# A recommendation tower on one core: layer 2 of the third tile behind the last Gram in place of dummy products, one turn inside layer 1, and layer 2 of the first tile ahead of a late turn

## The chip, the core and the metric

The kernel runs on one core of a Trainium2 chip. The metric is the device time of one execution in microseconds; less is better. Before the change it is 113.43 us, the median of three runs (113.14 to 113.64).

## What is computed

For each of 512 samples, 27 embedding rows of 128 numbers are looked up, one from each table. The products of all pairs of these rows (351 of them, the lower triangle of a 27 by 27 Gram matrix), with the 128 bottom features, go through three layers:

```
e = stack([tbl_f[ids[:, f]] for f in range(27)], axis=1)          # 512 x 27 x 128
x = einsum('bfd,bgd->bfg', e, e).reshape(512, 729)[:, TRIL_IDX]   # 512 x 351
h = concatenate([bottom, x, bottom], axis=1)                      # 512 x 607
h = maximum(h @ W_top1 + b_top1, 0)                               # 512 x 512
h = maximum(h @ W_top2 + b_top2, 0)                               # 512 x 256
y = h @ W_top3                                                    # 512 x 1
```

## The kernel before, in words

The samples are cut into four tiles (0 to 3) of 128. The tables are split in two kinds. The rows of 11 small ("hot") tables are found by products of the table with one-hot matrices on TensorE (`look_up`); they fill the first half of the program. The rows of 16 "cold" tables are fetched by 64 indirect DMAs, 16 for each tile, which GpSimd issues one after the other (L260, tile `rows`). Four such tables of one tile make a quad: quad i is tables 4(i mod 4) to 4(i mod 4)+3 of tile i // 4, so quads 8 to 11 belong to tile 2 and 12 to 15 to tile 3.

For each quad TensorE does a turn (`turn`, L316): four transposes from `rows` into one of two PSUM tiles, `turned0` and `turned1`, each waiting for its own gather. ScalarE (odd quads) or VectorE (even ones, from quad 8 on) copies them into `embed` (`take_quad`, L201). Of quad 15 the first two tables go to `turned1` and are copied by VectorE, the last two to `turned0`, behind VectorE's copy of quad 14, and are copied by ScalarE. When all quads of a tile are there, `grams` (L332) makes its Gram matrices, 64 products that show as 128 passes. VectorE and ScalarE copy the parts that are needed out of PSUM, 16 copies each for a tile (`take_over`, `take_under`, both through `copy_pairs`, L210).

Then come the layers. `layer1` makes four quarters m = 0 to 3 of the first layer: one product with the bottom features (`layer1_bottom`, L338) and four with the pairs (L358); VectorE does the ReLU of the even quarters (`relu1`, L488), ScalarE of the odd ones (L605). `layer2` (L369) makes two halves of four products; VectorE does the ReLU of the first half (`relu2`, L492) and ScalarE of the second (L609). `layer3` (L377) makes two products, one for each half, and ScalarE copies the result, y (`take_y`, L613). A product of two fp32 operands shows as two passes in the profile, and a transpose as one.

Each engine has its own list of this work, written out by hand at the end of its block, and does it in that order; semaphores join them. So an instruction that waits holds up everything that is listed behind it on its engine. The results of the layers share two PSUM banks, `mlp[:, 0, :]` and `mlp[:, 1, :]`. The list of TensorE ends with tile 3: its four products with the bottom features come ahead of the pairs, then `warm(10, ...)`, ten products of a zeroed tile whose result nobody reads (L269), then layers 1 to 3.

Of the kernel before, what the change touches and what calls it, by code (L numbers as in the profile page):

```python
# [11 lines left out]
P = 128  # L12
# [68 lines left out]
def build_dlrm(nc, ids_in, hot_ids_in, hot_in, cold_in, bottom_in, w_pairs_in, w_bot_in, w2_in, consts_in, ident_in, out):  # L81
    with ExitStack() as ctx:
# [42 lines left out]
        def h2_ps(m):  # L125
            return mlp[:, m, 2 * P:3 * P]

        y_ps = mlp[0:1, 1, 3 * P:4 * P]

        ids_loaded = sem("ids_loaded")  # L130
        consts_loaded = sem("consts_loaded")
# [72 lines left out]
        def copy_pairs(copy, t, quarters, over, lanes):  # L204
            for lane in lanes:
                split, under_col, over_col = LANES[lane]
                n, col = (S, over_col) if over else (split, under_col)
                for q in quarters:
                    own = gram[q * QUAD:q * QUAD + n, :].rearrange("i (g c) -> i c g", c=2 * QUAD)
                    last = copy(pairs[lane * QUAD:lane * QUAD + n, t % 2, :, q * QUAD:(q + 1) * QUAD],  # L210
                                own[:, q % 2 * S + col:q % 2 * S + col + JB, :])
            return last

        @block.sync
# [51 lines left out]
        def _(pe):  # L266
            def warm(n, where):
                for _ in range(n):
                    pe.matmul(where, cold[:, :], cold[:, :], start=True, stop=True)  # L269
# [33 lines left out]
            def turn(i):  # L303
                t, g = divmod(i, NG)
                if i >= 2:
                    if i - 2 in ACT_QUADS:
                        pe.wait_ge(quad_by_act, act_quads(i - 1))
                    else:
                        pe.wait_ge(quad_by_dve, dve_quads(i - 1))
                for k in range(FG):  # L310
                    c = g * FG + k
                    if i == LASTQ and k == FG // 2:
                        last.then_inc(quad_turned, 1)
                        pe.wait_ge(quad_by_dve, dve_quads(i))
                    pe.wait_ge(gathered[t % 2][c], (t // 2 + 1) * 16)
                    last = pe.transpose(turned_part(i, k), rows[:, t % 2, c, :], ident[:, :])  # L316
                last.then_inc(quad_turned, 1)

            def grams(t):
                pe.wait_ge(quad_by_act, act_quads((t + 1) * NG))  # L320
                if dve_quads((t + 1) * NG):
                    pe.wait_ge(quad_by_dve, dve_quads((t + 1) * NG))
                if t == 0:
                    pe.wait_ge(slots_zeroed, 1)
                    pe.wait_ge(found_taken, NH)
                else:
# [11 lines left out]
                pe.matmul(h1_ps(m), w_bottom[:, m * P:(m + 1) * P], bottomT[:, t * P:(t + 1) * P],  # L338
                          start=(m < 2), stop=False, skip_group_check=True)

            def layer1(t):
                for m in range(M1):
                    if m == 0:
                        pe.wait_ge(pairs_by_dve, t + 1)
                        pe.wait_ge(pairs_by_act, t + 1)
                        if t > 0:
                            pe.wait_ge(h2_by_dve, t)
                    elif m == 1:
                        if t > 0:
                            pe.wait_ge(y_ready, t)  # L350
                    elif m == 2:
                        pe.wait_ge(h1_by_dve, 2 * t + 1)
                    else:
                        pe.wait_ge(h1_by_act, 2 * t + 1)
                    if 0 < t < TILES - 1:
                        layer1_bottom(t, m)
                    for j in range(JB):
                        last = pe.matmul(h1_ps(m), w_pairs[:, j, m * P:(m + 1) * P], pairs[:, t % 2, j, :],  # L358
                                         start=False, stop=(j == JB - 1), skip_group_check=True)
                    last.then_inc(h1_summed, 1)  # L360

            def layer2(t):
                for m in range(M2):
                    for k in range(M1):
                        if m == 0 and k == 0:
                            pe.wait_ge(h1_by_dve, 2 * t + 2)
                        if m == 0 and k == 3:
                            pe.wait_ge(h1_by_act, 2 * t + 2)
                        last = pe.matmul(h2_ps(m), w2[:, k, m * P:(m + 1) * P], h1[:, k, :],  # L369
                                         start=(k == 0), stop=(k == M1 - 1))  # L370
                    last.then_inc(h2_summed, 1)

            def layer3(t):
                pe.wait_ge(h2_by_dve, t + 1)
                pe.wait_ge(h2_by_act, t + 1)
                for k in range(M2):
                    last = pe.matmul(y_ps, w3[:, k:k + 1], h2[:, k, :], start=(k == 0), stop=(k == M2 - 1))  # L377
                last.then_inc(y_summed, 1)

            pe.wait_ge(cold_set, 1)  # L380
# [33 lines left out]
                layer1_bottom(0, m)  # L414
            turn(10)
            layer1(0)
            turn(11)
            pe.wait_ge(w2_loaded, 16)
            layer2(0)
            grams(2)  # L420
            layer3(0)
            layer1(1)
            turn(12)
            layer2(1)
            turn(13)
            layer3(1)
            layer1(2)
            turn(14)
            turn(15)
            layer2(2)  # L430
            grams(3)
            layer3(2)
            pe.wait_ge(h2_by_dve, 3)
            pe.wait_ge(y_ready, 3)
            for m in range(M1):
                layer1_bottom(3, m)
            warm(10, turned[0][:, 0, :])
            layer1(3)
            layer2(3)
            layer3(3)  # L440
# [2 lines left out]
        def _(dve):  # L443
# [83 lines left out]
            relu2(1)  # L527
            take_quad(12)
            relu1(2, 0)
            relu1(2, 2)  # L530
            take_quad(14)
            take_quad(15)
            relu2(2)
            take_over(3, (0, 1))
            take_over(3, (2, 3))
            take_under(3, (0, 1))
            take_under(3, (2, 3))
# [5 lines left out]
        def _(act):  # L543
# [66 lines left out]

            def take_y(t):
                act.wait_ge(y_summed, t + 1)
                act.copy(y[0:1, t * P:(t + 1) * P], y_ps).then_inc(y_ready, 1)  # L613

            n = len(HOT[0][0])
            act.dma_start(consts[:, :], consts_in).then_inc(consts_loaded, 16)
# [45 lines left out]
            take_under(1, (0, 1))  # L662
            take_under(1, (2, 3))
            relu1(0, 3)
            take_quad(11)
            relu2(0)
            take_over(2, (0, 1))
            take_y(0)
            take_over(2, (2, 3))
            relu1(1, 1)  # L670
            take_under(2, (0, 1))
# [5 lines left out]
            relu1(2, 1)  # L677
            relu1(2, 3)
            take_quad(15)
            relu2(2)  # L680
            take_over(3, (0, 1))
            take_y(2)
            take_over(3, (2, 3))
            take_under(3, (0, 1))
            take_under(3, (2, 3))
            relu1(3, 1)
            relu1(3, 3)
# [53 lines left out]
```

## Time and profile before

| | |
|---|---|
| median of three runs | 113.43 us (113.14 to 113.64) |
| the profiled execution's own time | 114.12 us |
| its span, from first to last instruction | 112.1 us |
| busy: TensorE, VectorE, ScalarE, GpSimd | 104.6, 70.4, 63.5, 67.0 us |
| mean granted clock of TensorE | 0.998 |
| gathers (L260) | 64, 1.04 us each on GpSimd |
| dummy products at the end (L269) | 10, in 20 passes |

The span is what the views below divide up; the execution's own time is 2 us more, which lies outside of the first and last instruction. A busy share says little where an engine waits for others, so the views to read are the chain of waits (for each moment, the work that the end of the program waited for) and the timeline around its turning points. In the timeline a row merges like instructions in a row, and the brackets give the idle time before it and what ended it.

### The profile page before, as it was taken

The numbers are of one execution on the slowest core, as the hardware profiler recorded it, in microseconds if no ns is written. First come the engines' busy times: TensorE is split into PE (matmuls) and PEld (weight loads), VectorE is DVE, ScalarE is ACT, GpSimd is POOL, SyncE is SP. The second block draws the span as 40 slices with busy tenths as digits, with TensorE's granted clock in tenths as the row PEclk, the third lists the DMA queues.
The fourth block names the chain that finished last, engine by engine and source line by source line (L and its number), as shares of the span: only waits on it lengthen the run. The fifth ranks groups of instructions, "written<-read, shape, count | busy, mean of one in ns | idle before, by whom it ended". The sixth has DMA issues, their size and how long they took to land.

```text
span 112.1 us, 2666 instructions
## 1 busy us (share of the span) xinstructions
PE 104.6 (93%) x1096; PEld 94.1 (84%) x1096; DVE 70.4 (63%) x142; ACT 63.5 (57%) x128; POOL 67.0 (60%) x68
## 2 busy tenths in 40 slices
PE   6997899999999999998999999699999979969992
PEld 6983788888888888998999999598997979959980
DVE  5399999999999999910098046921793142078120
ACT  4259497996997990983096255711784112077111
POOL 0787777777788777877777777777777600000000
PEclk9999999999999999999999999999999999999999
DMA  2998999988769912121221122112211200000000
GB/s 40 345 257 316 335 390 382 331 319 299 214 185 392 392 64 53 50 50 47 64 59 47 53 57 64 48 47 60 63 47 47 61 15 0 6 0 0 0 0 1
DMA packets 5661, 14.57 MB, mean 130 GB/s; under 512 B 1681, under 2 KB 1937, under 8 KB 5522
## 3 DMA queue, kind: packets, MB, share of 16 engines
q1 hardware_dynamic: 3314, 10.06, 25.0%
q0 software_dynamic: 2048, 4.20, 13.5%
q10 hardware_dynamic: 288, 0.15, 0.7%
q8 instruction: 8, 0.13, 0.5%
q14 instruction: 3, 0.02, 0.1%
HBM read 14.41 MB, written 0.00 MB: 129 GB/s over the span
## 4 chain that ended last, share of the span: by engine, by line
POOL 45%; PE 31%; issue 14%; DMA 5%; ACT 2%; DVE 1%
POOL rows L260 45%; PE mlp L358 10%; PE gram L332 7%; PE mlp L369 6%; DMA rows<-in_cold,ids 4%; PE mlp L338 3%; PE turned L269 2%; PE turned L316 2%; DMA ids<-in_ids 2%; PE mlp L377 2%; ACT pairs L210 1%; DVE embed L201 1%; ACT distance L613 0%; ACT h L609 0%
## 5 line engine op out<-in xcount | busy, mean ns | idle before, releaser
L260 POOL DMA_INDIRECT rows<-in_cold,ids x64 | 66.8, 1044 | 21.7 <-issue 19.2
L298 PE MATMUL gram<-onehot,hi 128*128 128x512 f32 (+1 forms) x96 | 35.5, 378 | 1.0 <-ACT onehot L587 1.0
L298 PE MATMUL gram<-onehot,lo 128*128 128x512 f32 (+1 forms) x96 | 34.6, 368 | 0.0
L210 DVE COPY pairs<-gram 30x128 f32<-30x128 f32 (+4 forms) x64 | 18.1, 283 | 21.9 <-PE gram L332 16.4
L466 DVE TENSOR_SCALAR onehot<-hot_ids,consts 128x1024 fp32r<-128x1024 int16 (+1 forms) x45 | 29.9, 720 | 1.9 <-DMA hot_ids<-in_hot_ids 1.9
L210 ACT COPY pairs<-gram 30x128 f32<-30x128 f32 (+4 forms) x64 | 16.5, 258 | 14.8 <-PE gram L332 10.4
L298 PEld LDWEIGHTS gram<-onehot,hi 128*128 128x128 f32 x96 | 18.1, 188 | 5.0 <-ACT onehot L587 1.9
L298 PEld LDWEIGHTS gram<-onehot,lo 128*128 128x128 f32 x96 | 18.1, 189 | 2.8
L550 ACT CAST hi<-raw 128x1024 fp32r<-128x1024 f32 (+2 forms) x12 | 12.5, 1047 | 7.1 <-DMA raw<-in_hot 4.9
L332 PE MATMUL gram<-embed 128*64 128x60 f32 x512 | 15.8, 222 | 0.3 <-ACT embed L566 0.3
L332 PEld LDWEIGHTS gram<-embed 128*64 128x64 f32 x512 | 15.3, 138 | 1.0 <-issue 0.7
L358 PE MATMUL mlp<-pairs,w_pairs 128*128 128x128 f32 x128 | 16.0, 276 | 0.0
L358 PEld LDWEIGHTS mlp<-pairs,w_pairs 128*128 128x128 f32 x128 | 15.1, 192 | 0.2 <-DVE pairs L210 0.2
L450 DVE TENSOR_TENSOR lo<-raw,hi 128x1024 fp32r<-128x1024 f32 (+2 forms) x12 | 14.5, 1211 | 0.0
L316 PE MATMUL turned<-ident,rows 128*128 128x128 f32 x64 | 9.7, 274 | 1.5 <-DMA rows<-in_cold,ids 1.0
L316 PEld LDWEIGHTS turned<-ident,rows 128*128 128x128 f32 x64 | 7.6, 140 | 2.7 <-DMA rows<-in_cold,ids 1.2
L559 ACT COPY embed<-gram 128x1024 f32<-128x1024 f32 (+1 forms) x7 | 7.7, 1132 | 3.2 <-PE gram L298 3.2
L488 DVE TENSOR_SCALAR h<-mlp,consts 128x128 f32<-128x128 f32 x8 | 2.8, 351 | 8.9 <-PE mlp L358 8.9
L605 ACT ACTIVATE h<-mlp,consts 128x128 f32<-128x128 f32 x8 | 2.9, 367 | 9.5 <-PE mlp L358 9.4
L201 ACT COPY embed<-turned 128x512 f32<-128x512 f32 (+1 forms) x12 | 7.1, 596 | 1.8 <-PE turned L316 1.8
L369 PE MATMUL mlp<-h,w 128*128 128x128 f32 x64 | 7.9, 276 | 0.0
L369 PEld LDWEIGHTS mlp<-h,w 128*128 128x128 f32 x64 | 7.5, 192 | 0.0
(29 smaller groups left out, 73.9 us busy)
## 6 DMA issues: line engine op xcount, KB each, us to landing
raw<-in_hot SPq DMA_DIRECT2D x6, 512.0 KB, 5.4
raw<-in_hot SPq DMA_DIRECT2D x4, 640.0 KB, 4.6
hot_ids<-in_hot_ids SPq DMA_DIRECT2D x5, 256.0 KB, 6.5
rows<-in_cold,ids POOLq DMA_INDIRECT x64, 3.0
w_pairs<-in_w_pairs SPq DMA_DIRECT2D x1, 1024.0 KB, 7.1
raw<-in_hot SPq DMA_DIRECT2D x2, 256.0 KB, 3.9
w_bot<-in_w_bot SPq DMA_DIRECT2D x1, 512.0 KB, 6.8
w<-in_w SPq DMA_DIRECT2D x1, 512.0 KB, 8.0
```

What stands on the lines that cost most here:

```text
L201: return copy(embed[:, t * P:(t + 1) * P, a + k0:a + k1], turned[(i + (k0 > 0)) % 2][:, k0:k1, :].rearrange("d f s -> d s f"))
L210: last = copy(pairs[lane * QUAD:lane * QUAD + n, t % 2, :, q * QUAD:(q + 1) * QUAD], own[:, q % 2 * S + col:q % 2 * S + col + JB, :])
L260: pool.indirect_dma_start(out=rows[:, t % 2, c, :], out_offset=None, in_=cold_in[c], in_offset=bass.IndirectOffsetOnAxis(ap=ids[:, t * len ...
L298: last = pe.matmul(found[:, f, :], part[:, c % HILO, at:at + D], onehot[:, (KT_AT[h] + kt) % ONE, f, s0:s1], start=(kt == 0 and part is hi ...
L316: last = pe.transpose(turned_part(i, k), rows[:, t % 2, c, :], ident[:, :])
L332: last = pe.matmul(gram[q * QUAD:(q + 2) * QUAD, g * 2 * QUAD:g * 2 * QUAD + 2 * S], embed[:, at:at + 2, :].rearrange("d s f -> d (s f)"), ...
L358: last = pe.matmul(h1_ps(m), w_pairs[:, j, m * P:(m + 1) * P], pairs[:, t % 2, j, :], start=False, stop=(j == JB - 1), skip_group_check=True)
L369: last = pe.matmul(h2_ps(m), w2[:, k, m * P:(m + 1) * P], h1[:, k, :], start=(k == 0), stop=(k == M1 - 1))
L450: dve.tensor_tensor(lo[:, c % HILO, 0:n], raw[:, c % RAW, 0:n], hi[:, c % HILO, 0:n], ALU.subtract).then_inc(lo_ready, 1)
L466: dve.tensor_scalar(onehot[:, u % ONE, 0:n, :], hot_ids[:, a:a + n, :], consts[:, row:row + 1], None, ALU.is_equal).then_inc(onehot_by_dve, 1)
L550: act.copy(hi[:, c % HILO, 0:n], raw[:, c % RAW, 0:n]).then_inc(hi_ready, 1)
L559: last = act.copy(embed[:, :, slots[0]:slots[0] + n], gram[:, (h % 2 * 2 + k) * B:(h % 2 * 2 + k + n) * B].rearrange("d (f s) -> d s f", f=n))
```

## The change

It reorders the lists of TensorE, VectorE and ScalarE in three places, and takes the dummy products out.

Tile 0: layer 2 of tile 0 goes ahead of the turn of quad 11, and its layer 3 ahead of the Gram of tile 2. ScalarE follows: its ReLU of h2 goes ahead of the copy of quad 11, and the copy of y ahead of the pair copies.

Tile 2, layer 1: the turn of quad 14 goes between the quarters 1 and 2 of layer 1, and VectorE copies it between its two ReLUs.

Tile 2, layer 2: it goes behind the Gram of tile 3, with layer 3 behind it, and the ten dummy products are gone. VectorE does the ReLU of h2 between its first and second set of pair copies, ScalarE does it behind the second, and copies y behind the third.

Besides, y of tile 3 goes to the other PSUM bank, and the first product of its layer 3 waits for VectorE's half of h2 alone.

```
-        y_ps = mlp[0:1, 1, 3 * P:4 * P]
+        def y_ps(t):
+            return mlp[0:1, int(t < TILES - 1), 3 * P:4 * P]
@@ TensorE
-            def layer1(t):
-                for m in range(M1):
+            def layer1(t, ms=range(M1)):
+                for m in ms:
...
             def layer3(t):
                 pe.wait_ge(h2_by_dve, t + 1)
-                pe.wait_ge(h2_by_act, t + 1)
+                if t < TILES - 1:
+                    pe.wait_ge(h2_by_act, t + 1)
                 for k in range(M2):
-                    last = pe.matmul(y_ps, w3[:, k:k + 1], h2[:, k, :], start=(k == 0), stop=(k == M2 - 1))
+                    if t == TILES - 1 and k == 1:
+                        pe.wait_ge(h2_by_act, t + 1)
+                    last = pe.matmul(y_ps(t), w3[:, k:k + 1], h2[:, k, :], start=(k == 0), stop=(k == M2 - 1))
                 last.then_inc(y_summed, 1)
...
             layer1(0)
-            turn(11)
             pe.wait_ge(w2_loaded, 16)
             layer2(0)
+            turn(11)
+            layer3(0)
             grams(2)
-            layer3(0)
             layer1(1)
             turn(12)
             layer2(1)
             turn(13)
             layer3(1)
-            layer1(2)
+            layer1(2, (0, 1))
             turn(14)
+            layer1(2, (2, 3))
             turn(15)
+            grams(3)
             layer2(2)
-            grams(3)
             layer3(2)
-            pe.wait_ge(h2_by_dve, 3)
             pe.wait_ge(y_ready, 3)
             for m in range(M1):
                 layer1_bottom(3, m)
-            warm(10, turned[0][:, 0, :])
             layer1(3)
@@ VectorE
             relu1(2, 0)
+            take_quad(14)
             relu1(2, 2)
-            take_quad(14)
             take_quad(15)
+            take_over(3, (0, 1))
             relu2(2)
-            take_over(3, (0, 1))
             take_over(3, (2, 3))
@@ ScalarE
             relu1(0, 3)
+            relu2(0)
             take_quad(11)
-            relu2(0)
+            take_y(0)
             take_over(2, (0, 1))
-            take_y(0)
             take_over(2, (2, 3))
...
             take_quad(15)
+            take_over(3, (0, 1))
+            take_over(3, (2, 3))
             relu2(2)
-            take_over(3, (0, 1))
+            take_under(3, (0, 1))
             take_y(2)
-            take_over(3, (2, 3))
-            take_under(3, (0, 1))
             take_under(3, (2, 3))
```

Lines of the changed kernel are one to four higher than those of before. The first place is TensorE between layer 1 of tile 0 and layer 1 of tile 1. Before:

```order
L316 MATMUL turned1<-ident,rows 128x128 [waits gathered0_12,quad_by_act]
L316 MATMUL turned1<-ident,rows 128x128 [waits gathered0_13]
L316 MATMUL turned1<-ident,rows 128x128 [waits gathered0_14]
L316 MATMUL turned1<-ident,rows 128x128 [waits gathered0_15]
L369 MATMUL mlp<-h1,w2 128x128 [waits h1_by_dve,w2_loaded]
L369 MATMUL mlp<-h1,w2 128x128 x2
L369 MATMUL mlp<-h1,w2 128x128 [waits h1_by_act]
L369 MATMUL mlp<-h1,w2 128x128 x4
L332 MATMUL gram<-embed 64x60 [waits pairs_by_dve,pairs_by_act,quad_by_dve,quad_by_act]
L332 MATMUL gram<-embed 64x60 x63
L377 MATMUL mlp<-h2,consts 1x128 [waits h2_by_act,h2_by_dve]
L377 MATMUL mlp<-h2,consts 1x128
```

and now:

```order
L370 MATMUL mlp<-h1,w2 128x128 [waits h1_by_dve,w2_loaded]
L370 MATMUL mlp<-h1,w2 128x128 x2
L370 MATMUL mlp<-h1,w2 128x128 [waits h1_by_act]
L370 MATMUL mlp<-h1,w2 128x128 x4
L317 MATMUL turned1<-ident,rows 128x128 [waits gathered0_12,quad_by_act]
L317 MATMUL turned1<-ident,rows 128x128 [waits gathered0_13]
L317 MATMUL turned1<-ident,rows 128x128 [waits gathered0_14]
L317 MATMUL turned1<-ident,rows 128x128 [waits gathered0_15]
L381 MATMUL mlp<-h2,consts 1x128 [waits h2_by_act,h2_by_dve]
L381 MATMUL mlp<-h2,consts 1x128
L333 MATMUL gram<-embed 64x60 [waits pairs_by_dve,pairs_by_act,quad_by_dve,quad_by_act]
L333 MATMUL gram<-embed 64x60 x63
```

The turn of quad 11 (`gathered0_12` to `gathered0_15`) moved from ahead of layer 2 to behind it, and layer 3 from behind the Gram to ahead of it.

The second place is TensorE from the turn of quad 15 to layer 3 of tile 2. Before:

```order
L316 MATMUL turned1<-ident,rows 128x128 [waits gathered1_12,quad_by_act]
L316 MATMUL turned1<-ident,rows 128x128 [waits gathered1_13]
L316 MATMUL turned0<-ident,rows 128x128 [waits gathered1_14,quad_by_dve]
L316 MATMUL turned0<-ident,rows 128x128 [waits gathered1_15]
L369 MATMUL mlp<-h1,w2 128x128 [waits h1_by_dve]
L369 MATMUL mlp<-h1,w2 128x128 x2
L369 MATMUL mlp<-h1,w2 128x128 [waits h1_by_act]
L369 MATMUL mlp<-h1,w2 128x128 x4
L332 MATMUL gram<-embed 64x60 [waits pairs_by_dve,pairs_by_act,quad_by_dve,quad_by_act]
L332 MATMUL gram<-embed 64x60 x63
L377 MATMUL mlp<-h2,consts 1x128 [waits h2_by_act,h2_by_dve]
```

and now:

```order
L317 MATMUL turned1<-ident,rows 128x128 [waits gathered1_12,quad_by_act]
L317 MATMUL turned1<-ident,rows 128x128 [waits gathered1_13]
L317 MATMUL turned0<-ident,rows 128x128 [waits gathered1_14,quad_by_dve]
L317 MATMUL turned0<-ident,rows 128x128 [waits gathered1_15]
L333 MATMUL gram<-embed 64x60 [waits pairs_by_dve,pairs_by_act,quad_by_dve,quad_by_act]
L333 MATMUL gram<-embed 64x60 x63
L370 MATMUL mlp<-h1,w2 128x128 [waits h1_by_dve]
L370 MATMUL mlp<-h1,w2 128x128 x2
L370 MATMUL mlp<-h1,w2 128x128 [waits h1_by_act]
L370 MATMUL mlp<-h1,w2 128x128 x4
L381 MATMUL mlp<-h2,consts 1x128 [waits h2_by_act,h2_by_dve]
```

The Gram now stands right behind the turn, and layer 2 between the Gram and layer 3. The turn's wait for VectorE's copy of quad 14 (`quad_by_dve`) is as it was; what moved is when that copy is made.

The third place is ScalarE, from its copy of quad 15 to the last pair copies. Before:

```order
L201 COPY embed<-turned0 128x128x2 [waits quad_turned]
L609 ACTIVATE h2<-mlp,consts 128x128 [waits h2_summed]
L210 COPY pairs<-gram 30x4x32 [waits h1_summed,gram_ready]
L210 COPY pairs<-gram 30x4x32 x3
L613 COPY distance<-mlp 1x128 [waits y_summed]
L210 COPY pairs<-gram 30x4x32 x4
L210 COPY pairs<-gram 13x4x32 [waits over_by_act]
```

and now:

```order
L202 COPY embed<-turned0 128x128x2 [waits quad_turned]
L211 COPY pairs<-gram 30x4x32 [waits h1_summed,gram_ready]
L211 COPY pairs<-gram 30x4x32 x7
L612 ACTIVATE h2<-mlp,consts 128x128 [waits h2_summed]
L211 COPY pairs<-gram 13x4x32 [waits over_by_act]
L211 COPY pairs<-gram 13x4x32
L211 COPY pairs<-gram 11x4x32 x2
L616 COPY distance<-mlp 1x128 [waits y_summed]
```

The ReLU of h2 (L612) moved from ahead of the pair copies to behind eight of them, and the copy of y (L616) from behind four to behind twelve; four follow it.

## Rows read from the trace of the kernel before

**Rows 1.** The page: TensorE's busy time, and its granted clock in 40 slices.

```profile
PE 104.6 (93%) x1096; PEld 94.1 (84%) x1096; DVE 70.4 (63%) x142; ACT 63.5 (57%) x128; POOL 67.0 (60%) x68
PEclk9999999999999999999999999999999999999999
```

**Rows 2.** The chain of waits at tile 0: start us, us, what.

```profile
68.04 3.94 DMA rows<-in_cold,ids
...
74.14 3.88 PE gram L332 x128
78.02 0.53 PE mlp L377 x4
```

**Rows 3.** The chain of waits from the turn of quad 14 to layer 3 of tile 3.

```profile
91.24 0.45 PE turned L316 x4
...
91.72 0.70 DVE embed L201
...
92.47 0.44 PE turned L316 x2
92.90 1.79 PE mlp L369 x16
94.69 3.90 PE gram L332 x128
...
101.24 2.23 PE turned L269 x20
103.47 3.81 PE mlp L358 x32
...
109.15 0.38 ACT h L609
...
109.67 0.61 PE mlp L377 x4
```

**Rows 4.** The timeline around Gram 3: start us, us, engine, line, operation, [idle before <- releaser].

```profile
92.94 0.38 ACT L201 COPY embed<-turned 128x256 f32<-128x256 f32 x1 [1.29 <-PE turned L316]
...
98.62 4.76 DVE L210 COPY pairs<-gram 30x128 f32<-30x128 f32 x16 [4.43 <-PE gram L332]
99.71 0.25 ACT L613 COPY distance<-mlp 1x128 f32<-1x128 f32 x1
99.99 3.23 ACT L210 COPY pairs<-gram 30x128 f32<-30x128 f32 x12
...
100.11 1.13 PE L338 MATMUL mlp<-bottomT,w_bot 128*128 128x128 f32 x8 [1.01 <-ACT distance L613]
```

**Rows 5.** The timeline around layer 2 of tile 0 and Gram 2.

```profile
70.86 0.35 DVE L488 TENSOR_SCALAR h<-mlp,consts 128x128 f32<-128x128 f32 x1
...
71.54 0.37 ACT L605 ACTIVATE h<-mlp,consts 128x128 f32<-128x128 f32 x1
...
72.02 0.33 PE L316 MATMUL turned<-ident,rows 128*128 128x128 f32 x1 [0.97 <-DMA rows<-in_cold,ids]
...
72.39 0.62 ACT L201 COPY embed<-turned 128x512 f32<-128x512 f32 x1 [0.48 <-PE turned L316]
...
78.07 1.07 ACT L210 COPY pairs<-gram 30x128 f32<-30x128 f32 x4 [3.52 <-issue]
```

**Rows 6.** Gathers: landing in 60:112; the last two and their landing; queue 8 in 69:70.

```profile
DMA to landing us min/median/max: 2.4/2.5/3.9
...
L260 POOL DMA_INDIRECT rows<-in_cold,ids x2: 940/942/944, 86.8 to 88.0; - x2
...
DMA to landing us min/median/max: 2.4/2.9/3.4
...
q8 instruction: 1, 0.02, 5.5%
```

**Rows 7.** The clock: the last 1.1 us by windows (clock ahead of DMA), the first dummy products.

```profile
111.00:112.10 1.10, 0.00 (x0) 0.00 (x0) 0.00 (x0) 0.00 (x0) 0.00 (x0) 0.85 0.01 2
...
1.06 5.71 PE L269 MATMUL gram<-cold 128*128 128x128 f32 x28 [1.06 <-DVE cold L494]
```

More of the change, by code:

```diff
@@ L126, in h2_ps, with y_ps @@
             return mlp[:, m, 2 * P:3 * P]
-        y_ps = mlp[0:1, 1, 3 * P:4 * P]
+        def y_ps(t):
+            return mlp[0:1, int(t < TILES - 1), 3 * P:4 * P]
         ids_loaded = sem("ids_loaded")
@@ L210, in copy_pairs @@
                     last = copy(pairs[lane * QUAD:lane * QUAD + n, t % 2, :, q * QUAD:(q + 1) * QUAD],
-                                own[:, q % 2 * S + col:q % 2 * S + col + JB, :])
+                                own[:, q % 2 * S + col:q % 2 * S + col + JB])
             return last
@@ L339, in layer1_bottom, with layer1 @@
                           start=(m < 2), stop=False, skip_group_check=True)
-            def layer1(t):
-                for m in range(M1):
+            def layer1(t, ms=range(M1)):
+                for m in ms:
                     if m == 0:
@@ L374, in layer3 @@
                 pe.wait_ge(h2_by_dve, t + 1)
-                pe.wait_ge(h2_by_act, t + 1)
+                if t < TILES - 1:
+                    pe.wait_ge(h2_by_act, t + 1)
                 for k in range(M2):
-                    last = pe.matmul(y_ps, w3[:, k:k + 1], h2[:, k, :], start=(k == 0), stop=(k == M2 - 1))
+                    if t == TILES - 1 and k == 1:
+                        pe.wait_ge(h2_by_act, t + 1)
+                    last = pe.matmul(y_ps(t), w3[:, k:k + 1], h2[:, k, :], start=(k == 0), stop=(k == M2 - 1))
                 last.then_inc(y_summed, 1)
@@ L416, in _ @@
             layer1(0)
-            turn(11)
             pe.wait_ge(w2_loaded, 16)
             layer2(0)
+            turn(11)
+            layer3(0)
             grams(2)
-            layer3(0)
             layer1(1)
@@ L426, in _ @@
             layer3(1)
-            layer1(2)
+            layer1(2, (0, 1))
             turn(14)
+            layer1(2, (2, 3))
             turn(15)
+            grams(3)
             layer2(2)
-            grams(3)
             layer3(2)
-            pe.wait_ge(h2_by_dve, 3)
             pe.wait_ge(y_ready, 3)
@@ L436, in _ @@
                 layer1_bottom(3, m)
-            warm(10, turned[0][:, 0, :])
             layer1(3)
@@ L529, in _ @@
             relu1(2, 0)
+            take_quad(14)
             relu1(2, 2)
-            take_quad(14)
             take_quad(15)
+            take_over(3, (0, 1))
             relu2(2)
-            take_over(3, (0, 1))
             take_over(3, (2, 3))
@@ L612, in take_y @@
                 act.wait_ge(y_summed, t + 1)
-                act.copy(y[0:1, t * P:(t + 1) * P], y_ps).then_inc(y_ready, 1)
+                act.copy(y[0:1, t * P:(t + 1) * P], y_ps(t)).then_inc(y_ready, 1)
             n = len(HOT[0][0])
@@ L664, in _ @@
             relu1(0, 3)
+            relu2(0)
             take_quad(11)
-            relu2(0)
+            take_y(0)
             take_over(2, (0, 1))
-            take_y(0)
             take_over(2, (2, 3))
@@ L679, in _ @@
             take_quad(15)
+            take_over(3, (0, 1))
+            take_over(3, (2, 3))
             relu2(2)
-            take_over(3, (0, 1))
+            take_under(3, (0, 1))
             take_y(2)
-            take_over(3, (2, 3))
-            take_under(3, (0, 1))
             take_under(3, (2, 3))
```

## The prediction

> **What bounds the kernel now.** I read the page's shares first, then the chain of waits, then the timeline around two places of that chain, then the gathers' landings, and last the clock. TensorE is busy for 104.6 of 112.1 us at the full clock [rows 1], so time can only come out of its stream, or out of its few stops. The chain shows which. Until 68.04 it is GpSimd's stream of 64 gathers; then the last gather of quad 11 takes 3.94 us to land and from there on nearly everything is TensorE [rows 2, 3]. The reader is to see three things. At tile 0, TensorE waits for that landing, and layer 2 of tile 0 (1.79 us) stands behind it and ahead of Gram 2. At tile 3, the transposes of quad 15 wait for VectorE's copy of quad 14 (0.70 us), and then layer 2 of tile 2 stands ahead of Gram 3, though Gram 3 needs nothing of it [rows 3]. After Gram 3, which ends at 98.59, TensorE waits for the pair copies of VectorE (16 in 4.76 us) and ScalarE (12 of its 16 in 3.23 us [rows 4], four in 1.07 [rows 5]), and fills this time with 20 passes of dummy products, 2.23 us [rows 3]. A product of two fp32 operands shows as two passes.
>
> Whatever runs on TensorE behind Gram 3 lies beside those copies, so up to about 2.4 us of useful work can be moved there free of charge. That is what decides this change.
>
> **Part 1, tile 0: layer 2 ahead of turn 11, layer 3 ahead of Gram 2.** Layer 2 can't start at once when layer 1 is done: ScalarE's ReLU of the last quarter starts at 71.54 and takes 0.37, since pair copies are queued ahead of it [rows 5]. ScalarE's end reaches TensorE 0.14 later (109.15 + 0.38, then 109.67 [rows 3]). So product k=3 starts at 72.05. Ten passes of 0.112 (1.79 / 16 [rows 3]) and 0.16 to fill from rest end at 73.33. Four transposes take 0.44 to 73.77; ScalarE's copy of quad 11, 0.04 later, takes 0.62 [rows 5] to 74.43; plus 0.14, Gram 2 starts at 74.57. ScalarE's ReLU of h2 (0.37) fits in beside the turn, and layer 3 (0.5) beside the copy. Gram 2 takes 3.88, 3.95 from rest, to 78.52. Before, Gram 2 started at 74.14, behind layer 2, ended at 78.02, and layer 3 took 0.53 more: layer 1 of tile 1 starts at 78.55 [rows 2]. **Term a: 0.03 less**, nothing. The late landing is hidden now, but the copy of quad 11, which layer 2 used to hide, is in the open. From 78.5 to the second place only TensorE's own stream binds: the ReLUs between have 0.3 us of slack or more, and ScalarE's copy of y moved ahead of the pair copies is ready long before layer 1 of tile 1 asks for it.
>
> **Part 2, quad 14 inside layer 1 of tile 2.** The four transposes cost the same 0.45 wherever they stand. VectorE's copy of quad 14 now lies beside the last two quarters of layer 1 (2.2 us), so the stop between 91.69 and 92.47 goes [rows 3]. **Term b: 0.78 less.** The ReLU behind that copy on VectorE comes up to 0.7 late; only layer 2 of tile 2 reads it, over 5 us later. Late next would be the gathers: layer 1 ends at 91.21, and after quad 14's 0.44 the fourth transpose of quad 15 starts at about 91.98. The last gather is issued at 88.0 and the last two take 2.4 and 3.4 [rows 6], so it is there by 91.4. With the slowest landing of the stretch, 3.9, it would be there at 91.9: still in time. The change moves nothing past GpSimd's or SyncE's queue; GpSimd waits only for turns that were done before 62.
>
> **Part 3, layer 2 of tile 2 behind Gram 3.** **Term c: 1.79 less** [rows 3]. But layer 2 also covered ScalarE's copy of the second half of quad 15. Now Gram 3 waits 0.04 + 0.38 [rows 4] + 0.14, and 0.05 to fill from rest. The fill is an estimate; the most it can be is 0.22, since two transposes from rest took 0.44 where four in a stream took 0.45 [rows 3]. **Term d: 0.61 more.** ScalarE's ReLU of the last quarter of tile 2 stands ahead of that copy and ends some 0.03 before it; if that cover fails it costs up to 0.1. With a to d, Gram 3 ends 1.99 earlier, at 96.60; call that G.
>
> **Part 4, the wait behind Gram 3.** VectorE now does the ReLU of h2 among its pair copies: 0.35 [rows 5] and a start of 0.03. **Term e: 0.38 more**: layer 1 of tile 3 starts at G + 5.26, not G + 4.88 (103.47 - 98.59). TensorE's side is nearly as long: layer 2 to G + 1.8; ScalarE has eight pair copies (2.14), the ReLU (0.37), four copies (1.06) and y (0.25), to G + 3.91; 0.15 to TensorE (100.11, y having ended at 99.96 before), and the four products with the bottom features, 1.13 [rows 4], to G + 5.19. So 0.07 of slack: behind ScalarE's wait for layer 3 stand its last four pair copies, and behind TensorE's wait for y the bottom products. The dummy products (2.23) lay beside the copies and are worth nothing either way, as long as the clock stays.
>
> **Part 5, layer 3 of tile 3.** Its first product no longer waits for ScalarE. Four passes took 0.61; two from rest take about 0.44 [rows 3], two in a stream 0.22. **Term f: 0.20 less** (0.17 to 0.39).
>
> Sum: -0.03 - 0.78 - 1.79 + 0.61 + 0.38 - 0.20 = **-1.81 us**. The profiled execution's own time is 114.12; its span would go from 112.1 to 110.3. The median of the three runs is 113.43, 0.69 lower, and I take the change from it: **111.6 us**. A measurement of this kernel can tell about 0.5% from no change, 0.57 us.
>
> **Rival 1: the landing of 68.04 is late in the profiled run only.** The median landing is 2.5, and this one took 3.94 [rows 2, 6]. On time, it would be there at 70.6 and layer 2 of tile 0 would be bound by ScalarE's ReLU before as well: Gram 2 at 73.33, layer 1 of tile 1 at 77.74, and the new order, still 78.52, loses 0.78 there. The gain is 1.81 - 0.81 = 1.00: 112.4. For it speaks that the median is 0.69 below the profiled run. Against it: an instruction packet (queue 8) is carried in 69 to 70 [rows 6], and TensorE's program is the same up to there, so the fetch should come at the same place each time. The Trainium skill (DMA: Bandwidth & Descriptors, Queues, rings and completion order) says that a DMA engine takes turns between its queues a whole packet at a time; by that rule the landing is late in every run and the gain is 1.81, else 1.00. I lean to the first, since two stretches with late landings hold such a packet.
>
> **Rival 2, slower: the clock falls.** Where the dummies were, TensorE now has two stops: from G + 1.8 to G + 2.7 (it waits for ScalarE's ReLU) and from about G + 3.1 to G + 4.06 (it waits for y). Before, the clock was granted in full [rows 1] through two stops: 0.97 ahead of 72.02 and 1.01 ahead of 100.11 [rows 4, 5]. But it fell to its 1.2 GHz level by the end: 0.85 over 111.0 to 112.1 [rows 7], after the four passes of layer 3, which themselves followed a stop of 0.5, and 1.5 us of rest. The price from rows: the same dummy products took 5.71 for 28 passes at the start [rows 7], 0.204 each, against 0.112 later (2.23 / 20 [rows 3]); the profile grants 1.00 there too, so I take it as a bound. Layers 1 to 3 of tile 3 have 52 passes, at 0.08 to 0.09 more each 4.2 us or more: 111.6 + 4.2 = 115.8. From 22 slow passes on (1.81 / 0.084) the kernel is slower than before. Against it: neither new stop is longer than the ones that left the clock alone. The Trainium skill (TensorE: Matmul & The Clock Gate, HAM oscillation) says that rests between bursts of products bring the half-rate clock back. By it, this is the case to fear; the two stops in the trace with the clock at 1.00 speak against it for rests this short.
>
> **Rival 3: the copies slow down.** Layer 2's results now go to PSUM while both engines read Gram 3 there. ScalarE's four copies beside layer 1's products took 1.07 [rows 5], and its twelve behind Gram 3 3.23 [rows 4], the same for each, so I expect no loss; 10% on 16 copies would be 0.48, giving 112.1, and only 38% would cancel the gain (113.4).
>
> **How the numbers follow.** The forecast's mechanism with every cover in place: 0.64, own range 111.1 to 112.2 (f at its best and fills of nothing below; fills at 0.22 and ScalarE's slack gone above). Rival 1: 0.21. Rival 2: 0.07, of which 0.05 ends slower. Rival 3 or another cover lost: 0.08, half of it within 0.5% of before. The range from 111.0 to 112.9 takes in the first two and most of the third, and leaves out some 0.15. Faster by over 0.5% (below 112.86): 0.64 + 0.21 + 0.03 = 0.88; within 0.5%: 0.06; slower: 0.06.
>
> **What the profile after would show.** Right: layer 2 of tile 0 begins before turn 11, with a stop of about 0.4 for ScalarE in it; no stop of 0.8 between quads 14 and 15; Gram 3 starts near 92.6 and ends near 96.6; layer 1 of tile 3 starts near 101.9, 5.2 to 5.3 behind Gram 3, released by VectorE; PEclk 1.00 to the end; layer 3's last two passes alone behind ScalarE. Wrong would be: layer 1 of tile 1 starting later than before, a gather as what ends the wait of turn 15, passes of layer 1 of tile 3 at over 0.15 us, or bottom products that end behind the last pair copy.

## The result, and the profile after

| | before | changed |
|---|---|---|
| median | 113.18 us (112.83 to 113.64, 5 runs) | 111.82 us (111.35 to 112.05, 5 runs) |
| ratio | | 0.9866, 95% interval 0.9824 to 0.9908 |
| profiled execution: own time, span | 114.12, 112.1 | 111.82, 110.0 |

The kernel is faster by 1.36 us, 1.3%; a second set of six runs of it gave 111.86 and a ratio of 0.9855 (0.9802 to 0.9909). The forecast was 111.6, in a range of 111.0 to 112.9. The time came 0.2 us above it, and that it came so near is in part luck: the forecast started from a median of 113.43 before, which five runs put at 113.18. The gain was forecast as 1.81 and measured as 1.36. Every run carries its mean granted clock; the ratios leave out runs that the clock or another disturbance made over 1.5% longer than the fastest, and where such runs matter they are listed below.

From the page of the changed kernel, engine shares and granted clock, which answer to [rows 1]:

```profile
PE 102.7 (93%) x1076; PEld 91.7 (83%) x1076; DVE 70.5 (64%) x142; ACT 63.7 (58%) x128; POOL 67.1 (61%) x68
PEclk9999999999999999999999999999999999999999
```

TensorE has 20 passes less, the dummies. Its busy time fell by 1.9 us, where they took 2.23 [rows 3].

The timeline of the changed kernel at tile 0, which answers to [rows 5]:

```profile
66.92 3.74 PE L359 MATMUL mlp<-pairs,w_pairs 128*128 128x128 f32 x32
...
71.29 2.02 PE L370 MATMUL mlp<-h,w 128*128 128x128 f32 x16 [0.63 <-DVE h L491]
71.48 0.37 ACT L608 ACTIVATE h<-mlp,consts 128x128 f32<-128x128 f32 x1
...
73.15 0.60 PE L317 MATMUL turned<-ident,rows 128*128 128x128 f32 x4
...
73.78 0.59 ACT L202 COPY embed<-turned 128x512 f32<-128x512 f32 x1
...
73.86 0.60 PE L381 MATMUL mlp<-h,consts 128*1 128x128 f32 x4
...
74.43 3.95 PE L333 MATMUL gram<-embed 128*64 128x60 f32 x128
...
78.30 0.49 PE L339 MATMUL mlp<-bottomT,w_bot 128*128 128x128 f32 x2
```

Layer 2 now starts at 71.29, behind VectorE's ReLU, ahead of the turn (73.15). Gram 2 waits for ScalarE's copy of quad 11 and starts at 74.43 (before, in the same view: 74.08). Layer 3 stands ahead of it, so layer 1 of tile 1 follows at once, at 78.30 (before: 78.48).

The chain of waits from the turn of quad 15 to the end, which answers to [rows 3]:

```profile
91.50 0.45 PE turned L317 x4
91.96 0.02 issue
91.98 0.38 ACT embed L202
92.36 0.04 issue
92.40 3.97 PE gram L333 x128
...
101.60 3.84 PE mlp L359 x32
105.44 1.85 PE mlp L370 x16
107.29 0.02 issue
107.31 0.38 ACT h L612
107.69 0.04 issue
107.73 0.39 PE mlp L381 x2
```

The four transposes of quad 15 run through in 0.45; Gram 3 stands right behind them and the copy, and ends at 96.38 (before: 98.59). Between it and 101.60 the chain is VectorE's copies. What lies beside them is in the timeline, which answers to [rows 4]:

```profile
96.28 2.05 PE L370 MATMUL mlp<-h,w 128*128 128x128 f32 x16
96.40 2.17 ACT L211 COPY pairs<-gram 30x128 f32<-30x128 f32 x8 [4.05 <-PE gram L333]
...
97.60 0.35 DVE L495 TENSOR_SCALAR h<-mlp,consts 128x128 f32<-128x128 f32 x1
97.98 3.56 DVE L211 COPY pairs<-gram 30x128 f32<-30x128 f32 x12
98.59 0.37 ACT L612 ACTIVATE h<-mlp,consts 128x128 f32<-128x128 f32 x1
...
99.10 0.60 PE L381 MATMUL mlp<-h,consts 128*1 128x128 f32 x4 [0.77 <-ACT h L612]
100.07 0.26 ACT L616 COPY distance<-mlp 1x128 f32<-1x128 f32 x1
...
100.38 1.16 PE L339 MATMUL mlp<-bottomT,w_bot 128*128 128x128 f32 x8 [0.68 <-ACT distance L616]
101.60 3.84 PE L359 MATMUL mlp<-pairs,w_pairs 128*128 128x128 f32 x32
```

All of layer 2 is hidden (96.28 to 98.33), then TensorE has two stops, 0.77 and 0.68. The bottom products end at 101.54 and the last pair copy of VectorE at the same time. That does not make their slack nothing, since a product starts before the one ahead of it has ended; the run with the copy of y one place later, below, measures it.

### The profile page after: what moved, and what is told of

Its sections match the earlier page's. It is cut to its first block, busy times and chain, and to the rows that moved or that the text cites. A ratio compares the mean times of both kernels' runs of the same rounds, so it can differ in the third digit from the quotient of the medians.

```text
span 110.0 us, 2624 instructions
## 1 busy us (share of the span) xinstructions
PE 102.7 (93%) x1076; PEld 91.7 (83%) x1076; DVE 70.5 (64%) x142; ACT 63.7 (58%) x128; POOL 67.1 (61%) x68
## 4 chain that ended last, share of the span: by engine, by line
PE 72%; DVE 10%; DMA 9%; ACT 4%; issue 2%; ACTq 0%; DVEq 0%
PE gram L299 27%; PE gram L333 14%; PE mlp L359 11%; DVE pairs L211 6%; PE turned L317 6%; DMA raw<-in_hot 5%; PE mlp L370 5%; PE mlp L299 5%; DMA hot_ids<-in_hot_ids 3%; PE mlp L339 3%; DVE onehot L469 2%; PE mlp L381 1%; DVE lo L453 1%; ACT onehot L590 1%; ACT embed L562 1%
## 5 line engine op out<-in xcount | busy, mean ns | idle before, releaser
L359 PE MATMUL mlp<-pairs,w_pairs 128*128 128x128 f32 x128 | 16.0, 276 | 0.1
L359 PEld LDWEIGHTS mlp<-pairs,w_pairs 128*128 128x128 f32 x128 | 15.1, 192 | 0.3 <-DVE pairs L211 0.3
L590 ACT ACTIVATE onehot<-distance,consts 128x1024 fp32r<-128x1024 f32 (+1 forms) x7 | 7.2, 1033 | 0.2
L585 ACT ACTIVATE distance<-hot_ids,consts 128x1024 f32<-128x1024 int16 (+1 forms) x7 | 7.3, 1039 | 0.0
```

Source lines behind the costliest of these rows:

```text
L590: act.activation(onehot[:, u % ONE, 0:n, :], distance[:, 0:n, :], ACT.Relu, bias=consts[:, C_ONE:C_ONE + 1], scale=-1.0).then_inc(onehot_b ...
```

## The experiments

The profiled executions differ by 2.15 us up to the last copy (110.30 against 108.15), the medians by 1.36. The question was where the rest is. **Theory A**: part 1 (tile 0) is worth nothing, and the landing of 68.04 is late in every run. **Theory B**, which is rival 1: the landing is on time in most or part of the runs, and there part 1 costs up to 0.8. Beside it stood the clock, rival 2. Each part was made alone, and part 1 undone.

**Part 1 alone**, on the kernel before:

```
 TensorE:  layer1(0)  -turn(11)  layer2(0)  +turn(11)  +layer3(0)  grams(2)  -layer3(0)
 ScalarE:  relu1(0, 3)  +relu2(0)  take_quad(11)  -relu2(0)  +take_y(0)  take_over(2, (0, 1))  -take_y(0)
```

> The kernel before with part 1 alone (tile 0: layer 2 ahead of turn 11, layer 3 ahead of Gram 2). Theory A (the last gather of quad 11 is late in every run): no change, 0.0 us. Theory B (it is mostly on time, so that layer 2 no longer hides the copy of quad 11 and nothing is won): 0.6 to 0.8 us slower than before, a ratio near 1.006. Its own profile should show Gram 2 starting near 74.4 whatever the landing.

Measured: ratio 1.0034 (0.9999 to 1.0069), so some 0.4 us slower, with an interval that just reaches no change; the medians of all runs, 113.95 and 113.45, are 0.5 apart. That is between theory A and what theory B gives for a run with the gather on time. Gram 2 starts at 74.46 in its profile and layer 1 of tile 1 at 78.33, as in the changed kernel.

**Part 1 undone**, on the changed kernel, in two sets of six runs:

```
 TensorE:  layer1(0)  +turn(11)  layer2(0)  -turn(11)  -layer3(0)  grams(2)  +layer3(0)
 ScalarE:  relu1(0, 3)  -relu2(0)  take_quad(11)  +relu2(0)  -take_y(0)  take_over(2, (0, 1))  +take_y(0)
```

> The changed kernel with part 1 undone. Theory A: the same as the changed kernel, 1.4 to 1.8 us below before. Theory B: 0.6 to 0.8 us faster than the changed kernel, 2.0 to 2.2 below before, a ratio near 0.981. Its profile should show layer 1 of tile 1 starting at 77.7 if the gather is on time and at 78.5 if it is late.

> The changed kernel with part 1 undone, once more, now beside the changed kernel itself. If part 1 costs what it did alone (0.34%, 0.4 us; 0.78 us when the gather is on time, nothing when it is late), it is 0.3 to 0.7 us faster than the changed kernel in runs with a full clock. Some runs may show a clock of 0.985, as two of six did.

Measured: ratios 0.9823 (0.975 to 0.9895) and 0.9811 (0.9753 to 0.987). Two of the first set's six runs had a clock of 0.985 and took 113.33 and 114.67. In the second set the changed kernel ran on the same chip: 111.86 against 111.26, 0.6 us apart, though the two intervals overlap. The timeline of the first set's profile, TensorE at tile 0:

```profile
67.12 3.74 PE L359 MATMUL mlp<-pairs,w_pairs 128*128 128x128 f32 x32
...
70.69 0.68 PE L317 MATMUL turned<-ident,rows 128*128 128x128 f32 x4
...
71.48 2.02 PE L370 MATMUL mlp<-h,w 128*128 128x128 f32 x16
...
73.44 3.95 PE L333 MATMUL gram<-embed 128*64 128x60 f32 x128
77.31 0.60 PE L381 MATMUL mlp<-h,consts 128*1 128x128 f32 x4
...
77.84 0.49 PE L339 MATMUL mlp<-bottomT,w_bot 128*128 128x128 f32 x2
```

and of the second set's:

```profile
66.75 3.74 PE L359 MATMUL mlp<-pairs,w_pairs 128*128 128x128 f32 x32
70.32 0.49 PE L317 MATMUL turned<-ident,rows 128*128 128x128 f32 x3
71.56 0.33 PE L317 MATMUL turned<-ident,rows 128*128 128x128 f32 x1 [0.75 <-DMA rows<-in_cold,ids]
71.73 1.96 PE L370 MATMUL mlp<-h,w 128*128 128x128 f32 x16
73.62 3.95 PE L333 MATMUL gram<-embed 128*64 128x60 f32 x128
77.50 0.60 PE L381 MATMUL mlp<-h,consts 128*1 128x128 f32 x4
78.02 0.49 PE L339 MATMUL mlp<-bottomT,w_bot 128*128 128x128 f32 x2
```

In the first the gather is on time: the turn runs through, and layer 2 waits for VectorE's ReLU alone. In the second the landing took 3.4 and TensorE stopped for 0.75. The programs do not reach tile 0 at the same moment, so the ruler is the time from the start of layer 1 of tile 0 (L359 or L358, x32) to that of layer 1 of tile 1 (L339 or L338):

| order at tile 0 | landing of the gather, us | from layer 1 of tile 0 to layer 1 of tile 1 |
|---|---|---|
| old, on time (4 profiles) | 2.5 to 2.6 | 10.72 in each |
| old, late (4 profiles) | 3.4, 3.9, 3.1, 4.0 | 11.27, 11.49, 11.50, 12.34 |
| new (5 profiles) | 3.2 in one, on time in four | 11.37 or 11.38 in each |
| third order, below (1 profile) | on time | 11.16 |

So the landing differs between two runs of one kernel, and theory A falls. The new order costs 0.66 us where the gather is on time, and wins 0.1 to 1.0 where it is late enough; at 3.4 it still loses 0.1. A landing is counted from the issue of its gather, which does not stand at the same place in every run, so 3.1 could end later than 3.4 here. Theory B holds with a mixture.

What goes with a late landing shows in the DMA queues. From 68 to the turn's end, in the first set's profile and in the second set's (packets, MB, share of 16 engines; queue 0 carries the gathers, queue 8 instructions):

```profile
q0 software_dynamic: 75, 0.13, 17.7%
```

```profile
q0 software_dynamic: 96, 0.20, 21.5%
q8 instruction: 1, 0.02, 2.1%
```

and from 72 to 73 in the first set's:

```profile
q8 instruction: 1, 0.02, 7.9%
```

Where the landing is late, an instruction packet stands among the gather's; where it is on time, that packet comes only at 72 to 73. There it meets another gather: in the first set's profile the one issued at 71.0, which belongs to tile 3, took 3.9 to land. Over all 14 profiles, every gather issued from 66 on whose landing can be read and took 2.95 or more (37 of them) had an instruction packet start 0.4 to 2.2 behind its issue.

**Part 2 alone**, on the kernel before:

```
 TensorE:  -layer1(2)  +layer1(2, (0, 1))  turn(14)  +layer1(2, (2, 3))  turn(15)
 VectorE:  relu1(2, 0)  +take_quad(14)  relu1(2, 2)  -take_quad(14)  take_quad(15)
```

> The kernel before with part 2 alone (turn of quad 14 and its copy inside layer 1 of tile 2). Both theories: the stop between the turns of quads 14 and 15 goes and the kernel is 0.78 us faster, a ratio near 0.993. If the gathers end that wait instead, under 0.3 us.

Measured: ratio 0.994 (0.991 to 0.9971), 0.68 us. In its profile layer 1 of tile 3 starts at 102.77 where before it started at 103.44, with tile 1 at 78.60 against 78.48: 0.79 less. Its gather of quad 11 was late as well: the last transpose stopped 0.97 for it and started at 72.14. One of its twelve runs had a clock of 0.985 and took 114.94.

**Part 3 alone**, on the kernel before:

```
 TensorE:  -layer2(2)  grams(3)  +layer2(2)  layer3(2)  -pe.wait_ge(h2_by_dve, 3)  ...  -warm(10, ...)
 VectorE:  -relu2(2)  take_over(3, (0, 1))  +relu2(2)
 ScalarE:  -relu2(2)  take_over(3, (0, 1))  -take_y(2)  take_over(3, (2, 3))  +relu2(2)  take_under(3, (0, 1))  +take_y(2)
```

> The kernel before with part 3 alone (layer 2 of tile 2 behind Gram 3, no dummy products, and the lists of VectorE and ScalarE that go with it). By the terms c, d and e: 1.79 - 0.61 - 0.38 = 0.80 us faster; a bit more (up to 0.9) if the ReLU ahead of the copy of quad 15 is hidden better with the stop still there. If the clock falls without the dummies: slower than before, passes of layer 1 of tile 3 at over 0.15 us.

Measured: ratio 0.9891 (0.983 to 0.9951), 1.23 us, with an interval that reaches to the expected 0.80; the medians of all runs, 112.57 and 113.45, are 0.88 apart. One of its eight runs had a clock of 0.982 and took 114.49. The profile is the better ruler, though it is of a long run (113.99): from the third transpose of quad 15 to layer 1 of tile 3 it is 93.39 to 103.49 = 10.10 us, before 92.47 to 103.44 = 10.97, so 0.87. The same profile has the longest stop for a gather of all:

```profile
72.95 0.33 PE L316 MATMUL turned<-ident,rows 128*128 128x128 f32 x1 [1.82 <-DMA rows<-in_cold,ids]
```

**The dummy products taken out of the kernel before**, nothing moved (`-warm(10, turned[0][:, 0, :])`):

> The kernel before without the ten dummy products, so that TensorE rests from the bottom products to layer 1 of tile 3, 2.2 us, with a stop of 1.0 us shortly before. If the dummies are worth nothing (the forecast): no change, within 0.2 us, clock 1.00 to the end of layer 3. If they hold the clock (rival 2): passes of layer 1 of tile 3 at over 0.15 us and up to 4 us slower, in some runs or in all.

Measured: six runs. Two have a clock of 0.999 and 1.000 and took 113.26 both, as before (113.23). Four have a clock of 0.969 to 0.984 and took 115.31, 115.68, 116.17 and 116.92. So both expectations came true, each in its own runs: the dummies cost nothing, and without them the clock falls in four of six. It never fell in the kernel before: 54 runs, the lowest 0.998. The stops of TensorE there are 1.01 and 2.18, with the bottom products between them.

**A longer rest**: the same, with the copy of y behind all of ScalarE's pair copies (`-take_y(2)` behind the first four copies, `+take_y(2)` behind the last):

> The kernel before without the dummy products and with the copy of y of tile 2 behind all of ScalarE's pair copies, so that TensorE rests 4 us between layer 3 of tile 2 and the four bottom products. By the order alone (clock full): layer 1 of tile 3 starts 1.0 us later than before, 114.3. If rest is what takes the clock: nearly every run shows a granted clock of 0.97 to 0.985, passes of layer 1 of tile 3 take 0.18 to 0.21 us in place of 0.12, and the time is 116 to 118.

Measured: five of six runs have a clock of 0.970 to 0.985 and took 115.09 to 116.80, where 116 to 118 was expected; the sixth took 568 us at a full clock, for a reason that nothing here shows, and is left out. Here the profile catches the fall. The windows of it (length, busy times of TensorE, its weight load, VectorE, ScalarE, GpSimd, then granted clock, DMA share and GB/s):

```profile
98.00:100.00 2.00, 0.20 (x2) 0.00 (x0) 1.89 (x7) 1.89 (x8) 0.00 (x0) 1.00 0.00 0
100.00:102.00 2.00, 0.00 (x0) 0.00 (x0) 1.89 (x8) 1.92 (x8) 0.00 (x0) 0.66 0.00 0
102.00:104.00 2.00, 1.53 (x7) 1.57 (x8) 0.47 (x2) 0.30 (x2) 0.00 (x0) 0.50 0.00 0
104.00:106.00 2.00, 2.00 (x11) 2.00 (x11) 0.00 (x0) 0.00 (x0) 0.00 (x0) 0.50 0.00 0
106.00:108.00 2.00, 2.00 (x14) 2.00 (x13) 0.35 (x1) 0.20 (x1) 0.00 (x0) 0.63 0.00 0
108.00:110.00 2.00, 2.00 (x20) 2.00 (x19) 0.35 (x1) 0.54 (x2) 0.00 (x0) 1.00 0.00 0
```

and its timeline:

```profile
102.47 2.05 PE L338 MATMUL mlp<-bottomT,w_bot 128*128 128x128 f32 x8 [4.26 <-ACT distance L612]
...
104.31 5.25 PE L358 MATMUL mlp<-pairs,w_pairs 128*128 128x128 f32 x32
```

TensorE rests for 4.26. The clock falls from 2.4 to 1.2 GHz within that rest, stays there through the bottom products (2.05 in place of 1.13 [rows 4]) and most of layer 1 (5.25 in place of 3.81 [rows 3]), and is full again before layer 2. Price of one fall: 0.9 + 1.4 = 2.3 us. The passes begun in 104 to 106 number 11, 0.18 each, against 20 in 108 to 110, 0.10 each.

**The copy of y one place later**, on the changed kernel (`-take_y(2)` ahead of `take_under(3, (2, 3))`, `+take_y(2)` behind it):

> The changed kernel with the copy of y of tile 2 behind ScalarE's last four pair copies in place of ahead of them. TensorE's four bottom products then start 1.07 us later and end behind the pair copies: by the slack of 0.05 to 0.07 worked out ahead, layer 1 of tile 3 starts 1.0 us later and the kernel is 1.0 us slower than the changed one. If the slack were larger, the loss is smaller by as much.

Measured: ratio 0.9958 (0.9918 to 0.9998), so 0.0092 over the changed kernel, 1.0 us, with intervals that leave 0.6 either way. The profile says 0.76. The stop ahead of the bottom products grew:

```profile
102.01 1.16 PE L339 MATMUL mlp<-bottomT,w_bot 128*128 128x128 f32 x8 [1.76 <-ACT distance L616]
```

From the start of layer 2 of tile 2 they start 5.18 later (96.83 to 102.01), in the changed kernel 4.10 (96.28 to 100.38), so 1.08 was added. From there to the last copy of y it is 12.63 (to 109.46) against 11.87 (to 108.15), so 0.76 was lost: the slack is 0.32 and not 0.07. The forecast had layer 1 start when the bottom products end, 1.13 behind their start. In this run layer 1 starts 0.99 behind it (at 103.00) and, in the same stream, takes 3.74 in place of 3.84.

This kernel did something more: six of its twelve runs have a clock of 0.985 and took 114.15 to 114.94, where the other six took 112.08 to 113.09.

**Layer 3's early half undone**, on the changed kernel (both products wait for both halves of h2):

> The changed kernel with the early half of layer 3 undone: both products of the last layer 3 wait for both halves of h2, as before the change (y of tile 3 stays in the other bank). By term f: 0.17 to 0.22 us slower than the changed kernel. If the early half is worth nothing: the same.

Measured: ratio 0.9922 (0.9886 to 0.9958), some 0.6 us over the changed kernel, with intervals that overlap; the profile says 0.31, more than expected. From layer 1 of tile 3 to the last copy of y it takes 101.73 to 108.59 = 6.86 here and 101.60 to 108.15 = 6.55 in the changed kernel. The chain of this run:

```profile
107.82 0.14 issue
107.95 0.61 PE mlp L378 x4
```

Two passes more are 0.22, and the wait reaches TensorE 0.14 behind ScalarE's end where it is 0.04 in the changed kernel.

**A third order for tile 0**, on the changed kernel: `layer2(0, (0,))`, `turn(11)`, `layer2(0, (1,))`, `grams(2)`, `layer3(0)`, ScalarE as before.

> The changed kernel with tile 0 in a third order: first half of layer 2, turn 11, second half of layer 2, Gram 2, layer 3; ScalarE in the order of before. The second half (0.9 us) hides the copy of quad 11 (0.62 + 0.14), and the first half hides a late landing up to 72.4. Gram 2 should start at 73.8 and layer 1 of tile 1 at 78.1, whatever the landing. Against the changed kernel (78.3 in its profile) that is 0.15 to 0.25 us; against tile 0 as before (77.7 on time, 78.5 late) 0.4 worse or 0.4 better.

Measured: ratio 0.9871 (0.9809 to 0.9933), no difference from the changed kernel that the runs can tell. In the profile layer 1 of tile 1 starts at 78.25 in a program that stood 0.17 later at layer 1 of tile 0, so 0.22 is won there. The gather was on time there, so how this order does with a late one is not shown.

**Dummies in the two stops**, with part 1 undone (`warm(3, ...)` ahead of `layer3(2)` and behind it):

> The changed kernel with tile 0 as before the change, and three dummy products in each of the two stops behind layer 2 of tile 2 (ahead of layer 3, and ahead of the bottom products). The dummies lie in time that TensorE waits in anyway (0.67 us in stops of 0.8 and 0.9). If the clock can fall for these stops, no run of this kernel shows a granted clock under 0.99, where two of six of the one with tile 0 undone did (0.985, 1.2 to 2.5 us longer). If the clock is no matter: the same times as tile 0 undone, low ones too, 111.3 to 111.9.

Measured: ratio 0.9819 (0.9756 to 0.9882), lowest clock 0.999. It costs nothing. Whether it guards the clock stays open, since the same kernel without these dummies had no fall either in the second set (six runs, lowest clock 0.999).

**The changed kernel again:**

> The changed kernel as it is, beside the other three of this job. If the parts add up (tile 0 alone cost 0.34%, turn 14 alone won 0.60%, layer 2 alone won 1.09%), it is 1.3 to 1.4% below before. Its profile should show Gram 2 starting at 74.3 to 74.6 whatever the landing.

Measured: ratio 0.9855 (0.9802 to 0.9909), 111.86 us; Gram 2 at 74.61. The parts alone sum to 0.34 - 0.60 - 1.09 = -1.35%, part 5 not counted, each with an interval of 0.3 to 0.6%.

## Why the prediction was right, and where it was not

The direction and the range hold, and so do the terms b to f. Term a holds for a late gather alone. Profile against profile, both with a late gather, each between the same marks:

| term | forecast | measured | marks |
|---|---|---|---|
| a, tile 0 | -0.03 | -0.18 | start of layer 1 of tile 1, 78.48 and 78.30 |
| b, quad 14 | -0.78 | -0.76 | from there to the last transpose's end, 92.90 and 91.96 |
| c + d, Gram 3 | -1.18 | -1.26 | from there to Gram 3's end, 5.69 and 4.43 |
| e, ReLU of h2 | +0.38 | +0.37 | Gram 3's end to layer 1 of tile 3, 4.85 and 5.22 |
| f, layer 3 | -0.20 | -0.31 | from there to the last copy of y, 6.86 and 6.55 |
| sum | -1.81 | -2.14 | |

Of a, 0.07 was there already ahead of tile 0's layer 1. **The step that failed** is how term a, and with it the sum, was carried to the median. I took the landing of 68.04 for late in every run, with a chance of 0.64 for all covers in place, and rival 1 (it is late in the profiled run only) for 0.21. The runs show a mixture. Eight profiles are of kernels with the old order at tile 0. In four the last transpose is late (72.02, 72.14, 72.95, 71.56), and all four have an instruction packet between 69 and 71; in the other four the gather is on time, and the packet comes between 72.1 and 72.7. Over all 14 profiles, whatever the order, the packet is early in five, with landings of 3.1 to 4.0, and later than 72 in nine, with 2.6 at most where the landing could be read.

Where the gather is on time, term a is 0.66 more, not 0.03 less. Then the measured terms sum to 0.66 - 0.76 - 1.26 + 0.37 - 0.31 = -1.30, and the medians moved by 1.36 and 1.37. So the median run looks like one with the gather on time, and the profiled run before was not such a one. This is argued: no run but the profiled ones tells its landing, and the interval of the ratio is 0.5 us to either side. Without part 1 the terms sum to -1.96, and with part 1 undone the ratios give 2.0 and 2.1 us less than before.

Part 1 does buy evenness. Of the 54 runs of the kernel before, all at full clock, 12 took 0.9 us or more over the median of their set; of the 11 runs of the changed kernel and the 12 with part 1 alone none took over 0.45 more. A late gather is the likely reason, and not shown run by run.

For the late landing I had leaned on the Trainium skill's rule of turns by whole packets (DMA: Bandwidth & Descriptors, Queues, rings and completion order), by which a DMA engine takes turns between its queues a whole packet at a time. The rule agrees with the runs, since packet and lateness came together, in the 37 landings above too; that the one causes the other was not tried by itself. What was wrong was my own step: TensorE's program is the same up to there, so the packet should come at the same place. It doesn't; it comes at 69 to 70.5 or behind 72.

A smaller miss in part 1: I had layer 2 stop for ScalarE's ReLU until 72.05. It started at 71.29, its first three products took until 71.96 and ScalarE had ended at 71.85, so there was no stop. Gram 2 started 0.14 earlier than forecast, half of it from ahead of tile 0.

**Parts 2 and 3** came as worked out, and what I named as covers held: ScalarE's ReLU of the last quarter ended 0.07 ahead of the copy of quad 15, the last gather was in time, VectorE's ReLU behind the copy of quad 14 hurt nobody. **Part 4** had the path right and its slack too small: 0.07 forecast, 0.32 by the profile with the copy of y one place later. **Part 5** was undersized: besides two passes it wins a shorter way from ScalarE to TensorE (0.04 in place of 0.14).

That way is shorter in two places more, which the forecast took as 0.14 and 0.15 as well. Gram 3 starts 0.04 behind ScalarE's copy (92.36, 92.40), and the bottom products start 0.05 behind the copy of y (100.33, 100.38), before 0.15 (99.96, 100.11). In layer 3 and ahead of the bottom products the long case has two waits listed ahead of the product and the short case one, since the change also took out TensorE's spare wait `h2_by_dve` there. Gram 3 has four waits and the short way nevertheless, so what decides it is open.

**Rival 2** was real, though not where I gave it 0.07. The clock stayed full (0.998 or more) in all 26 runs of the changed kernel and of the two that differ from it at tile 0's split or layer 3's wait. In the others without dummies, which have the same two stops, it fell in 2 of 12 (part 1 undone) and 1 of 8 (part 3 alone). With a stop of 1.76 it fell in 6 of 12, with no dummies and layer 2 not moved (a stop of 2.18) in 4 of 6, with a rest of 4.26 in 5 of 5. It also fell in one of twelve runs of part 2 alone, which has its dummies, so not every fall hangs on them. The longer TensorE rests there, the more often it falls in these runs. The dummy products were no waste then, and layer 2 in their place does most of their office: 3 falls in 46 runs, against 4 in 6. That the change itself never falls is not shown by its 11 runs. My bound for the price, 4.2 us for all 52 passes, was too high, since a fall passes: 2.3 in the profile, 1.3 to 3.7 by the runs. The Trainium skill (TensorE: Matmul & The Clock Gate, HAM oscillation) says that rests between bursts bring the half-rate clock back; the trace of the long rest agrees (0.50 from about 100.7 on).

**Rival 3** did not occur: VectorE's twelve copies beside layer 2 and 3 took 3.56, 0.297 each, as 4.76 / 16 before [rows 4].

The best time came from part 1 undone: 0.9811 against before. It beats the changed kernel by 0.5%, which the intervals don't separate. The profiles say why it should: 0.66 in each run with the gather on time. Two of its twelve runs were slowed by the clock.

## What to carry to other kernels

Before work is moved off a late transfer, ask what the moved work was hiding: here layer 2 hid a copy, and in the new order this copy is paid in every run (0.66 us) for a lateness that is there in five profiles of 14. One profile shows one draw of a transfer's landing; a term that rests on a landing at the far end of its range belongs in the sum with a share, not whole. Slack behind a stream of products is counted from where the next product may start, which is ahead of where the last one ends. And dummy products that cost nothing in the profile are to be judged by the clocks of many runs.

## What the runs showed of the hardware

The last gather of quad 11, 128 rows, landed after 2.5 or 2.6 us, but after 3.1, 3.2, 3.4, 3.9 and 4.0 in the five profiles that carry an instruction packet meanwhile; and that packet starts at 69.1 to 70.4 or at 72.2 and later, although the program ahead is the same. TensorE's clock fell within a rest of 4.26: full over 98 to 100, 0.50 while it worked from 102.47 to 106, full again over 108 to 110. Whether it falls at all for shorter rests differs between runs of one kernel: in 6 of 12 with a stop of 1.76, in 3 of 46 with stops of 0.77 and 0.68. A product that follows another in a stream starts ahead of the other's end: layer 1 began 0.99 behind the start of eight passes that show as 1.16.
